# Attention softmax in two halves of the keys, with normalisation, transposition and weighing moved one unit later

### Which function is being tuned?

```python
mod = (silu(c) @ wmod)                       # sa, ca, ga, sb, cb, gb; ga, gb kept away from 0
h = layernorm(x) * (1 + ca) + sa
q, k, v = h @ wq.T, h @ wk.T, h @ wv.T       # rotary on q and k
att = softmax(q @ k.T / sqrt(128))           # 2048 x 2048 per head
x = x + ga * ((att @ v) @ wo.T)
h = layernorm(x) * (1 + cb) + sb
x = x + gb * bitlinear(silu(bitlinear(h, w1)) * bitlinear(h, w2), w3)
# bitlinear needs mean(abs(w)) of the whole weight matrix before it can round w
```

### Which lines change?

A unit's scores, maximum and exponential go in two halves of 1,024 keys, each half with its own signal: `PA` is refilled by halves. One `tensor_scalar` joins the two maxima and scales; the two sums of the exponentials are added before the reciprocal. VectorE now does, in unit u, the maximum of u, the copy of the transposes of u - 2, the normalisation of u - 1, then the evictions of both M items and its share of the abs sums. TensorE does the items first and the transposes of u - 1 last in the unit. The places of the items in a head are shuffled so that the weighing of a pair of units comes one unit later, and one weighing more is left for the end.

```diff
--- before.py
+++ after.py
@@ -41,22 +41,22 @@
         g = h // 4 + 1
         p = [("K", h + 1, t) for t in range(4)] + [("Q", h + 1, t) for t in range(2)]
         p += [("V", g, 4 * (h % 4) + t) for t in range(4)]
-        place = {0: (0, 1), 1: (2, "a"), 2: (3, "m0"), 3: (4, "a"),
-                 4: (5, 6), 5: (7, "a"), 6: (8, "m1"), 7: (9, "a")}[i]
+        place = {0: (0, "a"), 1: (1, 2), 2: (3, "a"), 3: (4, "m0"),
+                 4: (5, "a"), 5: (6, 7), 6: (8, "a"), 7: (9, "m1")}[i]
     elif h < 15:
         p = [("K", h + 1, t) for t in range(4)] + [("Q", h + 1, t) for t in range(2)]
-        place = {0: (0, None), 1: (1, "a"), 2: (2, "m0"), 3: (None, "a"),
-                 4: (3, None), 5: (4, "a"), 6: (5, "m1"), 7: (None, "a")}[i]
+        place = {0: (0, "a"), 1: (1, None), 2: (2, "a"), 3: (3, "m0"),
+                 4: (4, "a"), 5: (5, None), 6: ("m1", "a"), 7: (None, None)}[i]
     else:
         p = []
-        place = {0: (None, None), 1: (None, "a"), 2: ("m0", None), 3: (None, "a"),
-                 4: (None, None), 5: (None, "a"), 6: ("m1", None), 7: (None, "a")}[i]
+        place = {0: (None, "a"), 1: ("m0", None), 2: (None, "a"), 3: (None, None),
+                 4: (None, "a"), 5: ("m1", None), 6: (None, "a"), 7: (None, None)}[i]
     out = []
     for w in place:
-        if w is None or (w == "a" and u < 3):
+        if w is None or (w == "a" and u < 4):
             out.append(None)
         elif w == "a":
-            out.append(("AV", (u - 3) // 2, 0))
+            out.append(("AV", (u - 4) // 2, 0))
         elif w == "m0" or w == "m1":
             out.append(("M", 2 * h + (w == "m1"), 0))
         else:
@@ -72,7 +72,7 @@
     ITEMS += [("V", 0, 4 * tg + t) for t in range(4)]
 for u in range(NU):
     ITEMS += [it for it in unit_items(u) if it]
-ITEMS.append(("AV", 63, 0))
+ITEMS += [("AV", 62, 0), ("AV", 63, 0)]
 INDEX = {it: n for n, it in enumerate(ITEMS)}
 FREED = []
 for n, it in enumerate(ITEMS):
@@ -705,27 +705,43 @@
             e.tensor_reduce(out=accw[:, n:n + 1], in_=part(absr, n % 4, 1024), axis=AX.X,
                             op=ALU.add, apply_absolute_value=True).then_inc(v_abs)
 
+        def row_max(u):
+            for hf in range(2):
+                e.wait_ge(pe_s, 2 * u + hf + 1)
+                c = 2 * (u % 2) + hf
+                e.tensor_reduce(out=nm[:, c:c + 1], in_=part(PA, hf, 1024), axis=AX.X, op=ALU.max,
+                                negate=True).then_inc(v_max)
+            e.wait_ge(v_max, 2 * u + 2)
+            c = 2 * (u % 2)
+            e.tensor_scalar(out=nm[:, 4 + u % 4:5 + u % 4], in0=nm[:, c:c + 1],
+                            scalar1=nm[:, c + 1:c + 2], scalar2=SCALE_S, op0=ALU.min,
+                            op1=ALU.mult).then_inc(v_bias)
+
+        def normalise(u):
+            c = 2 * (u % 2)
+            e.wait_ge(a_exp, 2 * u + 2)
+            e.tensor_tensor(out=lsum[:, 4 + u % 2:5 + u % 2], in0=lsum[:, c:c + 1],
+                            in1=lsum[:, c + 1:c + 2], op=ALU.add).then_inc(v_rec)
+            e.wait_ge(v_rec, 2 * u + 1)
+            e.reciprocal(out=lsum[:, 6 + u % 2:7 + u % 2],
+                         in_=lsum[:, 4 + u % 2:5 + u % 2]).then_inc(v_rec)
+            e.wait_ge(v_rec, 2 * u + 2)
+            e.tensor_scalar_mul(out=part(pex, u % 2, 2048), in0=part(pex, u % 2, 2048),
+                                scalar1=lsum[:, 6 + u % 2:7 + u % 2]).then_inc(v_norm)
+
         for u in range(NU):
-            e.wait_ge(pe_s, u + 1)
-            e.tensor_reduce(out=nm[:, u % 4:u % 4 + 1], in_=PA[:, :], axis=AX.X, op=ALU.max,
-                            negate=True).then_inc(v_max)
-            e.wait_ge(v_max, u + 1)
-            e.tensor_scalar_mul(out=nm[:, 4 + u % 4:5 + u % 4], in0=nm[:, u % 4:u % 4 + 1],
-                                scalar1=SCALE_S).then_inc(v_bias)
+            row_max(u)
+            if u >= 2:
+                copy_t(u - 2)
             if u:
-                unit_evict(unit_items(u - 1)[1])
-            if u:
-                copy_t(u - 1)
-            e.wait_ge(a_exp, u + 1)
-            e.reciprocal(out=lsum[:, 4 + u % 4:5 + u % 4],
-                         in_=lsum[:, u % 4:u % 4 + 1]).then_inc(v_rec)
-            e.wait_ge(v_rec, u + 1)
-            e.tensor_scalar_mul(out=part(pex, u % 2, 2048), in0=part(pex, u % 2, 2048),
-                                scalar1=lsum[:, 4 + u % 4:5 + u % 4]).then_inc(v_norm)
-            unit_evict(unit_items(u)[0])
+                normalise(u - 1)
+            for it in unit_items(u):
+                unit_evict(it)
             for n in ABS_AT[u]:
                 if ON_DVE[n]:
                     abs_sum(n)
+        copy_t(NU - 2)
+        normalise(NU - 1)
         copy_t(NU - 1)
 
         e.wait_ge(a_abs, NABS)
@@ -1040,14 +1056,17 @@
             e.wait_ge(v_bias, u + 1)
             if u >= 2:
                 e.wait_ge(pe_t, 2 * u - 2)
-            e.activation(out=part(pex, u % 2, 2048), in_=PA[:, :], func=AF.Exp,
-                         bias=nm[:, 4 + u % 4:5 + u % 4], scale=SCALE_S,
-                         accum_out=lsum[:, u % 4:u % 4 + 1]).then_inc(a_exp)
+            for hf in range(2):
+                c = 2 * (u % 2) + hf
+                e.activation(out=part(pex, 2 * (u % 2) + hf, 1024), in_=part(PA, hf, 1024),
+                             func=AF.Exp, bias=nm[:, 4 + u % 4:5 + u % 4], scale=SCALE_S,
+                             accum_out=lsum[:, c:c + 1]).then_inc(a_exp)
             evict(unit_items(u)[0])
             for n in ABS_AT[u]:
                 if not ON_DVE[n]:
                     abs_sum(n, part(absr, n % 4, 1024), abs_ld[n % 4], 16 * (n // 4 + 1))
         evict(unit_items(NU - 1)[1])
+        evict(("AV", 62, 0))
         evict(("AV", 63, 0))
 
         def stats2(tt):
@@ -1253,13 +1272,16 @@
         def scores(u):
             h, i = u // 8, u % 8
             if i == 0:
-                e.wait_ge(p_kq, 6 * (h + 1))
-            if u:
-                e.wait_ge(a_exp, u)
+                e.wait_ge(p_kq, 6 * h + 5 if h else 6)
+            elif i == 4:
+                e.wait_ge(p_kq, 6 * h + 6)
             for kb in range(4):
+                if u and kb % 2 == 0:
+                    e.wait_ge(a_exp, 2 * u - 1 + kb // 2)
                 ins = e.matmul(part(PA, kb, 512), part(part(qsb, h % 2, OWN), i, 128),
                                part(part(ksb, h % 2, T), kb, 512), start=True, stop=True)
-            ins.then_inc(pe_s)
+                if kb % 2:
+                    ins.then_inc(pe_s)
 
         def transpose_p(u):
             e.wait_ge(v_norm, u + 1)
@@ -1284,10 +1306,11 @@
                     ln_transpose(tg + 1, ((0, 1), (2, 3), (4, 5, 6, 7))[t - 1])
         for u in range(NU):
             scores(u)
+            item(unit_items(u)[0])
+            item(unit_items(u)[1])
             if u:
                 transpose_p(u - 1)
-            item(unit_items(u)[0])
-            item(unit_items(u)[1])
+        weigh_values(62)
         transpose_p(NU - 1)
         weigh_values(63)
 
@@ -1308,7 +1331,7 @@
         e.wait_ge(y_ld, 48)
         for b, cnt in enumerate(freed_for([("AV", p, 0) for p in range(60, 64)])):
             e.wait_ge(g_free[b], cnt)
-        e.wait_ge(a_exp, NU)
+        e.wait_ge(a_exp, 2 * NU)
         for tt in range(NTT):
             for c in range(4):
                 if tt == 0:
```

### What did one profiled run look like?

How to read it: one execution, slowest core, us unless ns; L and a number is a source line. 1 busy time by engine, 2 the same in 40 slices (tenths; PEclk the granted TensorE clock), 3 DMA queues, 4 the chain that set the end, 5 groups by cost and what they waited for, 6 DMA issues and landing times.

```text
span 2860.4 us, 41038 instructions; the slowest of 8 cores (2820.8 to 2860.4 us)
## 1 busy us (share of the span) xinstructions
PE 2513.5 (88%) x14000; PEld 1236.4 (43%) x14000; DVE 1877.9 (66%) x2228; ACT 1483.3 (52%) x1813; POOL 811.9 (28%) x685
## 2 busy tenths in 40 slices
PE   1278899899989987769799999999999978899999
PEld 0234445455445544434344444444444433344443
DVE  4454677777767777757767777777777777724332
ACT  0123455555555555426866666666666656543331
POOL 1033566655556655600012222222222200000000
PEclk9989999999999998989899999999999988899988
DMA  9962877978787789663366666667766643366452
GB/s 176 208 162 71 209 190 204 226 203 218 210 226 210 198 223 243 146 173 133 133 222 229 229 234 227 229 234 228 234 225 234 228 163 103 96 228 196 156 181 85
DMA packets 155949, 552.25 MB, mean 193 GB/s; under 512 B 17360, under 2 KB 25168, under 8 KB 150112
## 3 DMA queue, kind: packets, MB, share of 16 engines
q1 hardware_dynamic: 136160, 465.73, 48.8%
q0 software_dynamic: 19584, 83.89, 17.7%
HBM read 612.71 MB, written 20.74 MB: 221 GB/s over the span
## 4 chain that ended last, share of the span: by engine, by line
PE 67%; DMA 9%; DVE 8%; issue 6%; ACT 4%; POOL 3%; another core or an unknown queue 2%; SPq 0%; DVEq 0%; ACTq 0%; POOLq 0%
PE PA L1334 16%; PE PC L1334 8%; PE PB L1334 8%; PE PA L1388 8%; PE PC L1210 7%; PE PC L1203 5%; DMA absr<-w 5%; PE PC L1388 4%; PE PB L1388 4%; PE PA L1260 2%; DVE nm L710 2%; PE PB L1270 2%; PE PC L1224 2%; ACT pex L1043 2%
## 5 line engine op out<-in xcount | busy, mean ns | idle before, releaser
L827 DVE TENSOR_SCALAR tern<-wld 128x1024 bf16<-128x1024 f32 x384 | 372.7, 995 | 443.3 <-ACT wld L1111 264.1
L1111 ACT ACTIVATE wld<-wld,cst,rws 128x1024 f32<-128x1024 f32 x384 | 462.8, 1231 | 239.6 <-DMA wld<-w 238.3
L1334 PE MATMUL PA<-q,tern 128*128 128x512 bf16 x2048 | 449.2, 380 | 6.3 <-DVE tern L831 4.6
L1043 ACT ACTIVATE pex<-PA,nm 128x2048 bf16<-128x2048 f32 x128 | 251.7, 1967 | 329.9 <-DVE nm L713 329.9
L530 POOL TENSOR_TENSOR sqacc<-sqacc,ubuf 128x1024 f32<-128x1024 f32 x64 | 196.1, 3065 | 696.0 <-ACT ubuf L1122 696.0
L1210 PE MATMUL PC<-h_sb,wrg 128*128 128x512 bf16 x1536 | 362.7, 392 | 30.0 <-ACT yst L1015 13.3
L710 DVE TENSOR_REDUCE nm<-PA 128x1 f32<-128x2048 f32 x128 | 292.5, 2285 | 94.8 <-PE PA L1260 93.9
L1334 PEld LDWEIGHTS PA<-q,tern 128*128 128x128 bf16 x2048 | 200.9, 98 | 249.1 <-issue 9.1
L1388 PE MATMUL PA<-tern,hff 128*128 128x512 bf16 x1024 | 262.7, 416 | 39.5 <-ACT hff L1158 38.0
L1203 PE MATMUL PC<-wvb,h_sb 128*128 128x512 bf16 x1024 | 244.6, 395 | 27.3 <-DMA wvb<-wv 27.3
L1210 PEld LDWEIGHTS PC<-h_sb,wrg 128*128 128x128 bf16 x1536 | 150.1, 100 | 207.8 <-issue 57.3
(11 more groups left out here) (199 smaller groups left out, 3338.1 us busy)
## 6 DMA issues: line engine op xcount, KB each, us to landing
wld<-w SPq DMA_DIRECT2D x512, 512.0 KB, 5.5
absr<-w SPq DMA_DIRECT2D x256, 512.0 KB, 6.5
wrg<-wmr POOLq DMA_DIRECT2D x64, 512.0 KB, 11.1
mring<-wmc POOLq DMA_DIRECT2D x8, 2048.0 KB, 48.8
xrg<-x SPq DMA_DIRECT2D x16, 1024.0 KB, 12.2
wrg<-wk POOLq DMA_DIRECT2D x16, 512.0 KB, 10.5
wrg<-wq POOLq DMA_DIRECT2D x16, 512.0 KB, 14.3
wvb<-wv POOLq DMA_DIRECT2D x16, 512.0 KB, 9.1
```

The source lines that it names most:

```text
L827: e.tensor_scalar(out=part(tn, hf, 1024), in0=weights(tau, hf), scalar1=MAGIC, scalar2=-1.0, op0=ALU.subtract, op1=ALU.max).then_inc(v_t)
L1043: e.activation(out=part(pex, u % 2, 2048), in_=PA[:, :], func=AF.Exp, bias=nm[:, 4 + u % 4:5 + u % 4], scale=SCALE_S, accum_out=lsum[:, u ...
L1111: e.activation(out=weights(tau, hf), in_=weights(tau, hf), func=AF.Identity, scale=rws[:, col:col + 1], bias=cst[:, 2:3]).then_inc(a_mg)
L1334: i = e.matmul(part(us[f % 2], th, 512), part(tn, kc, 128), q12[:, kc * OWN + th * 512:kc * OWN + (th + 1) * 512], start=(kc == 0), stop=( ...
```

### How long did it take before?

| what | before |
|---|---|
| median time | 2845.33 us |
| profiled execution's own time | 2861.92 us |
| its span (slowest core) | 2860.4 us |
| PE (matmul) busy | 2513.5 us, 88% |
| DVE busy | 1877.9 us, 66% |
| ACT busy | 1483.3 us, 52% |
| chain that ended last, by engine | PE 67%, DMA 9%, DVE 8%, issue 6%, ACT 4% |
| of it, absr<-w loads | 5% |

### What was predicted before the run?

TensorE was taken to bound most of the attention stage, with transfers and then VectorE setting the pace in the last heads. The sum was 2845 - 28 - 10 + 2 = 2809 us, between 2775 and 2855.

### Faster or slower?

New time over old: 1.0149, so slower.

The changed kernel takes 2885.6 us (median; 2881.82 to 2889.71). The ratio to the kernel before is 1.0149, 95% interval 1.0122 to 1.0175: about 1.5% slower; it compares fast executions alone, and those of the kernel before took 2841.47 and 2845.33 us. The profiled execution's slowest core spans 2883.4 us; PE is busy 2481.0 us (86%), DVE 1922.5 us, ACT 1507.2 us. The share of PE in the chain that ended last went from 67% to 26%, that of DVE from 8% to 24%.

A forecast was written before the change was run, and what follows sets the result against it.

The forecast's parts named there:

- the case held likeliest: Whole kernel: a time within 2% of the kernel before, chance 0.71; faster by over 2% 0.22, slower by over 2% 0.07.
- items ahead of the transposes take their wait away: TensorE's order: with PA refilled by halves, removes about two thirds of 43.6 us; transposes waited 16.0, 14.8 for the normalisation.
- the 28 us: TensorE in the attention stage: about two thirds of the 43.6 us waited ahead of scores and transposes should go.
- The scores' wait: TensorE ahead of scores: 27.6 us in all, 19.9 for the exponential, to be cut by refilling PA by halves.
- The wait ahead of projections: TensorE ahead of projections: 22.7 us, put down to late transfers upstream and expected to stay.
- The tail: End of the attention stage: VectorE no longer idles for the exponential, about 10 us less of the last 75.
- The price of the halves: Per unit perhaps 0.4 us more on VectorE, about 0.2 on ScalarE; mostly off the path, 2 us in all.
- The mechanism named for the slower side: VectorE paces all 128 units, with 0.4 us added each and abs-chunk waits: about 2896 us; slower by over 2%, chance 0.07.
- The clock: TensorE with fewer gaps may see a higher clock, worth a few us, set against denser transfers.

### Why was the prediction wrong?

A unit here is one block of 128 queries of one head; the attention stage has 128 of them. P is the unit's matrix of exponentials, and the items are the other products that TensorE does in a unit: projections for later heads, the weighing of the values, pieces of the modulation rows.

- **What was forecast.** 2809 us, between 2775 and 2855, from 28 us less waiting of TensorE, 10 us less in the last units, and 2 us more for the added instructions. Measured: 2885.6 us, 1.5% slower (ratio 1.0149, 1.0122 to 1.0175). That this still lies within 2%, the case held likeliest, speaks for nothing: the direction was wrong.
- **The step that failed: that items ahead of the transposes take their wait away.** It stood for the transposes' share of the 28 us, 16.0 of the 43.6 us that were waited, and it looked at TensorE's side alone. The transposes of P of unit u - 1 stay in TensorE's unit u and only go to its end, but their normalisation, on VectorE, goes behind the two maxima and the copies of unit u. The scores of unit u + 1 come behind the transposes, and the next maxima behind the scores. That closes a loop through both engines, of 6.9 us in a round at the full clock and 8.15 us in one in which the clock had fallen. On the slowest core TensorE waited 153.8 us ahead of transposes for the normalisation, 22.9 us before. In units 0 to 95, which have two items each, the wait is 0.7 us a unit, and less waiting for items and a higher clock pay for most of it; from unit 96 on, with fewer items, it is 2.6 us a unit (means of the cores).
- **The main cause, shown:** TensorE's transposes wait for a normalisation that the new order starts too late. With nothing but these transposes moved once more, behind the scores of the next unit, where their normalisation is done, the changed kernel went from 1.0149 to 0.9965 of before (about 52 us), this wait to 5.5 us, and the last units, 114 to 127, from 101.0 to 79.0 us, with every instruction of the other engines still there. TensorE then waits ahead of the scores instead, and idles about as long as in the kernel before (106.8 and 107.7 us; 154.4 us in the changed kernel).
- **The order did not lose the 40 us of the units alone.** With the new places of the items alone, then the new order of the engines with them, then the halves too, the units take 14.6, 13.8 and 11.7 us more, step by step: the places lose it in units 96 to 113 (15.8 us), the order in 114 to 127 (16.0 us), the halves in 0 to 95 (13.9 us).
- **The scores' wait** for the exponential, 19.9 us, did go, as forecast, to nothing. The wait ahead of projections (22.7 us), held to stay, went as well. But these waits, 50.3 us with all of the scores', between 330 and 1,190 us, are outweighed by 89 us more ahead of the transposes (16.0 to 105.0 us).
- **The tail.** VectorE was to idle less in the last units, for 10 us. It no longer waits for its own exponential (12.6 us before, mean of the cores, units 114 to 127), but its wait for the next scores, behind the loop, went from 6.0 to 27.9 us: those units went from 87.2 to 101.0 us.
- **The price of the halves** was put off the path, at 2 us in all. With the halves alone, in the order of before, the kernel took 1.0062 of its time, and units 0 to 95 777.8 instead of 757.9 us; with the order and the places alone, the maximum whole, those units took 753.2 us, and 767.1 us with the halves too. So the halves cost 14 to 20 us there as long as the normalisation is what TensorE waits for; with the transposes moved behind the next scores the same units took 742.5 us, halves and all.
- **What was not looked at: the places.** The new order of the items was read as free. Alone it made the kernel 1.0041 of before (1.0000 to 1.0081), with 15.8 us more in units 96 to 113: the loads of the next heads' weights are released by the items, and on one core came nine in 19 us, beside the chunks of w1 and w2 that VectorE and ScalarE sum up (the abs chunks) and that have only four buffers. Spreading eight other loads of that stretch gave 10.5 us of these units back; the rest is not settled.
- **The mechanism named for the slower side** was VectorE as the pace of every unit, by 0.4 us more work and by its waits for the abs chunks, 2896 us. The time is near, by luck. VectorE idles more for scores than before (105.6 against 57.5 us), and where it is nearly full (27.89 of 30 us in the last head, with the transposes moved) it runs the units faster than the kernel before. The waits for the chunks did grow, from 23.2 to 69.4 us on VectorE (mean of the cores), but they come with the places: with these alone they are 65.4 us. About 36 us of the transposes' wait lie right behind them.
- **The clock** was counted as a small gain. It was one in the window from 770 us (0.95 to 0.98) and a loss in the last units: from 0.87 to 0.82 over units 114 to 127 (mean of the cores), and 0.72 from 1,260 us, where TensorE stood idle up to 4.57 us ahead of the transposes. A round that began at the lower level took 1.24 us longer than the next one.

### What carries over to other kernels?

When a step is moved later on one engine and its consumer later on another, write down the round trip of one iteration through all engines, in both new orders, before counting the waits that go: a wait that is removed in one place can come back in another, as here ahead of the transposes. Put work that does not depend on that round between a producer and its consumer, on both engines; here one position, behind the next scores instead of ahead of them, was worth 1.8%. Where a change has several parts, run each alone: here the three parts lost about as much each, in different stretches. And items that release loads carry the loads' timing with them: after a reshuffle, look at when the transfers go out, not only at how many there are.

### What did the runs show of the hardware?

- **A sum of one element a row took up to 1.24 us.** VectorE's addition of two columns of 128x1 took 0.150 us, mean of 644, where no GpSimd operation was under way at its start (issues of transfers left out), and 0.64 us, mean of 380, where one was (all cores of the changed kernel). The normalisation, 128x2048 in bf16, took 0.754 us and 1.24 us in the same two cases. The join of the two maxima, also 128x1 but a `tensor_scalar`, took 0.21 us in both. The Trainium skill's page "SBUF — State Buffer", section "SBUF: two separate sides", says that VectorE and GpSimd share a pair of ports which the first to start holds for its whole instruction; among the VectorE operations that take part it names those with two SBUF inputs, against a GpSimd operation that reads SBUF. The addition agrees.
- **TensorE's clock was lower where it paused longer.** Over units 114 to 127 the granted clock was 0.82 in the changed kernel, 0.88 with the transposes moved and 0.87 before (means of the cores). In a window of 30 us of the last head the changed kernel had TensorE busy 15.99 us with 115 products, in pieces between waits of up to 4.57 us, at 0.72; with the transposes moved it was busy 17.60 us with 180 products and shorter waits, at 1.00. The scores of a unit took 1.03 us at the full level (2.4 GHz) and 1.91 us at the lower one (1.2 GHz), medians of 824 and 85 units of the changed kernel. The Trainium skill's page "TensorE: Matmul & The Clock Gate", section "Part 1: The HAM clock gate (the "warmup" mystery)", says that the throttled state is the default and that activity releases it; the two windows agree.
